# The MLP's last steps and the scan's first batch in one block, and a LoRA stage that keeps its turned tiles, in a float32 kernel on one core

## The chip, the core and the metric

The kernel runs on one core of a Trainium2 chip. The metric is the device time of one execution in microseconds (us); less is better. Five engines work beside each other, each through its own list of instructions in order: TensorE (PE: matmuls, with PEld its weight loads), VectorE (DVE), ScalarE (ACT), GpSimd (POOL) and SyncE (SP), which here only issues DMAs. They wait for one another through semaphores. Sums of matmuls land in PSUM, everything else lies in SBUF; both have 128 partitions.

## What is computed

Four layers over x of 8 x 256 tokens of 512 values, each with a layer norm in front, a layer norm behind and a residual sum:

```python
x = x + ln(mlp(ln(x)))       # silu(x Wg), smaller half of each row by |.| set to 0, times (x Wu), times Wd; I = 1376
x = x + ln(router(ln(x)))    # top 8 of 64 experts: x * sum(w) + w @ expert_bias
x = x + ln(scan(ln(x)))      # selective scan, per batch of 256 tokens
x = x + ln(lora(ln(x)))      # x W^T plus gated LoRA: top 2 of 8 experts, capacity by counts over all tokens

def scan(h):
    x, z = split(h @ in_proj)                     # 1024 channels each
    xc = silu(conv_b + sum_k conv_w[k] * shift(x, k))      # K = 4 taps
    dt_r, B, C = rmsnorm of the three parts of xc @ x_proj # 32, 16, 16
    dt = softplus(dt_r @ dt_proj + dt_bias)
    h_t = exp(dt_t * A) * h_(t-1) + dt_t * B_t * xc_t      # A = -exp(A_log), 16 states per channel
    return ((sum_n h * C + D * xc) * silu(z)) @ out_proj
```

## The kernel before

Three blocks follow one another, each with its own SBUF and PSUM tiles; a block starts when every engine has ended the one before.

**MLP and router** (`mlp_and_router`, tiles named a_...): 16 tiles of 128 tokens, software-pipelined in steps -2 to 18 (`SPAN`; 5 to 12 in a loop, the others written out). Step s searches the threshold of tile s on VectorE (`search`, then `activate`), projects tile s+1 on TensorE (`project`, L639), turns and projects down tile s (`turn_act_and_down`, L667 and L681), finishes the MLP's residual of tile s-1 (`residual`, `second_norm`), routes tile s-2 (`turn_x2` L648, `route` L658, `shift_logits`, `exponentials`, `choose`, `turn_dense` L699, `mix_experts` L705) and sums up tile s-3 (`make_mix`, `add_mix` L318, store L244). The last projection is in step 14; steps 15 to 18 only drain. Each engine's order within a step is that of its `step` function: TensorE takes turn_x2, gate, route, up, count_open, turn and down, turn_dense, turn_x, mix_experts; ScalarE takes the copy for route, gate and up, the exponentials, the copies of the turned act, the copy of denseT (L601); VectorE takes search, make_mix and statistics, shift_logits, the two normed outputs, residual, activate, second_norm, choose.

**Scan** (`selective_scan`, tiles c_...): 8 batches of 256 tokens. A table of 32 slots per batch (`PLAN`) sets the order: in each slot one group of four states of one 128-channel block goes through decay (ScalarE, L1081), input product (GpSimd, L1024), scan and product (VectorE, L1198 and L1200) and sum (TensorE, L1293), and beside it a task of the *next* batch's front (norm, turn, x, conv, ssm, z, dt) or the last batch's output runs. ScalarE runs its main work two slots ahead and GpSimd three (`AHEAD`), and some tasks come one slot later on ScalarE (`BEHIND`). Before batch 0 one round of slots runs with the front alone (`one(lambda d: -1 + d, ...)`). At the block's start SyncE loads x_in of batch 0 and ten small tensors and then out_proj (L932 to L943), GpSimd makes constants (L996 to L1011), ScalarE loads a table and takes the exponential of A_log (L1070), VectorE negates it (L1187) and spreads the convolution's taps over diagonals (`conv_diag`, 32 instructions, L1224). B and C of a batch are written to DRAM and read back as rows spread over all partitions (`share_rows`, L959 and L969). x_in of batch 1 is asked for in slot 0 of batch 0 (`norm` on SyncE, L932), and VectorE's `norm` waits for it between the first scan of batch 0 and the second.

**Gated LoRA** (`gated_lora`, tiles d_...): 16 tiles. The first round norms each tile (L1613), turns it (L1788, copy to xnT L1742) and takes gate hidden and lora_A (L1804). Since xnT has two places, the second round norms and turns each tile again (`renormalise`, `turn_again`, `move_x_again`), takes the main matmuls (L1822), and adds the LoRA part (L1831 turn, L1836) once the gates' counts over all tokens are known. `AHEAD = 3`: main runs three tiles ahead of lora, in four banks. Then VectorE norms and adds (L1715 to L1726), GpSimd takes the inverse root (L1585), SyncE stores.

Of the kernel before, what the change touches and what calls it, by code (L numbers as in the profile page):

```python
# [11 lines left out]
P = 128  # L12
F32 = mybir.dt.float32
I32 = mybir.dt.int32
ALU = mybir.AluOpType
# [66 lines left out]
def mlp_and_router(nc, io, next_weights, x_in_dram, x_out_dram):  # L82
# [22 lines left out]
    with ExitStack() as ctx:  # L105
        def sb(name, shape, dt=F32):
            return ctx.enter_context(nc.sbuf_tensor("a_" + name, shape, dt))

        def bank(name):
            return ctx.enter_context(nc.psum_tensor("a_" + name, [P, 512], F32))  # L110

        def sem(name):
            return ctx.enter_context(nc.semaphore("a_" + name))
# [10 lines left out]
        x_in = sb("x_in", [P, 2, H])  # L124
        x_res = sb("x_res", [P, 2, H])
        x_out = sb("x_out", [P, 2, H])
        xn = sb("xn", [P, H])
        xnT = sb("xnT", [P, 2, HC, P])
        gate = sb("gate", [P, 2, I])
        mag = sb("mag", [P, 2, I])  # L130
# [3 lines left out]
        signs = sb("signs", [P, I])  # L134
        sign_sum = sb("sign_sum", [P, 1])
        up = sb("up", [P, 2, I])
        work = sb("work", [P, I])
        act = sb("act", [P, IC * P])
        actT = sb("actT", [P, IC, P])
        mix_normed = sb("mix_normed", [P, H])  # L140
        normed = sb("normed", [P, H])
        x_mid = sb("x_mid", [P, 2, H])
        xn2 = sb("xn2", [P, 2, H])
        xn2T = sb("xn2T", [P, HC, P])
        mix = sb("mix", [P, H])
# [10 lines left out]

# [22 lines left out]
        take = sb("take", [P, 1], I32)  # L179

# [7 lines left out]
        gate_in = [sem(f"gate_in{j}") for j in range(NC)]  # L188
        up_in, down_in, router_in = sem("up_in"), sem("down_in"), sem("router_in")
        consts_ready = sem("consts_ready")  # L190
        x_loaded = [sem(f"x_loaded{j}") for j in range(2)]
        res_loaded = [sem(f"res_loaded{j}") for j in range(2)]
        stored = [sem(f"stored{j}") for j in range(2)]
        vars_ready, rstds_ready = sem("vars_ready"), sem("rstds_ready")
        mid_var, mid_rstd = sem("mid_var"), sem("mid_rstd")
        mix_normed_ready = sem("mix_normed_ready")
        xn_ready = sem("xn_ready")
        xnT_done, xnT_copied = sem("xnT_done"), sem("xnT_copied")
        mm_done, mm_moved = sem("mm_done"), sem("mm_moved")
        mag_ready, guess_parts, guess_ready = sem("mag_ready"), sem("guess_parts"), sem("guess_ready")  # L200
        counting, product_ready = sem("counting"), sem("product_ready")
        open_ready, open_counted = sem("open_ready"), sem("open_counted")
        act_ready = sem("act_ready")
        actT_done, actT_copied = sem("actT_done"), sem("actT_copied")
        down_done, down_read = sem("down_done"), sem("down_read")
        x_mid_ready = sem("x_mid_ready")
        xn2_ready = sem("xn2_ready")
        xn2T_done, xn2T_copied = sem("xn2T_done"), sem("xn2T_copied")
# [3 lines left out]
        x_ready = sem("x_ready")  # L212
        dve_order = sem("dve_order")
        pace = sem("pace")
        block = ctx.enter_context(nc.Block())
        SPAN = (-2, 5, (TILES - 8) // 2, TILES + 2)
        assert TILES % 2 == 0 and TILES >= 10

# [1706 lines left out]
```

## Time and profile before

| what | value |
|---|---|
| median of three runs | 1874.33 us (1872.75 to 1877.02) |
| the profiled execution's own time | 1874.61 us |
| its span in the profile | 1872.8 us |
| TensorE busy | 1668.4 us, 89% |
| VectorE busy | 1500.1 us, 80% |
| ScalarE busy | 977.7 us, 52% |
| GpSimd busy | 885.7 us, 47% |
| mean granted clock of TensorE | 0.962 |

The span is cut into 40 slices of 46.8 us on the page; the first thirteen hold the MLP, slices 14 to 36 the scan, the last four the LoRA stage. Times in rows are counted from the span's start. A granted clock of 1.00 is TensorE's full 2.4 GHz, 0.50 is 1.2 GHz; between them a window mixes the two.

### The profile page before, as it was taken

What the parts mean: (1) busy time and instruction counts of PE and PEld (TensorE: products, weight loads), DVE (VectorE), ACT (ScalarE), POOL (GpSimd) and SP (SyncE); (2) the same over time, 40 slices, a digit from 0 to 9 for tenths busy, and PEclk for the clock granted to TensorE, in tenths of its full rate; (3) what the DMA queues carried; (4) which work ended last, traced back from release to release, by engine and by line L of the source; (5) the groups of instructions that cost most, each with busy time, mean ns of one, the idle gap of its engine ahead of it and who ended that gap; (6) DMA issues with size and microseconds to landing.
All of it is one profiled execution on the core that took longest, in us unless ns stands there. A gap on an engine that the chain in (4) does not pass through costs nothing. (4 is left out here: it accounts for less than half of the span.)

```text
span 1872.8 us, 21996 instructions
## 1 busy us (share of the span) xinstructions
PE 1668.4 (89%) x6290; PEld 1112.6 (59%) x6290; DVE 1500.1 (80%) x2277; ACT 977.7 (52%) x2002; POOL 885.7 (47%) x684
## 2 busy tenths in 40 slices
PE   8999999999964779989999999999899999674997
PEld 3454454444432558768767677777687677442743
DVE  4778877878873159999899898998898999994455
ACT  3234343343320368678677676686786776550311
POOL 1111111111111057768777677777677777770111
PEclk9999999999986899999999999999999999997989
DMA  8001000000000220300300301102103003003101
GB/s 305 23 12 34 18 25 28 17 18 29 12 17 17 67 102 1 114 1 1 124 1 1 125 1 71 55 1 91 36 1 124 1 1 114 1 1 124 36 34 57
DMA packets 40013, 86.01 MB, mean 46 GB/s; under 512 B 8337, under 2 KB 9617, under 8 KB 39889
## 3 DMA queue, kind: packets, MB, share of 16 engines
q1 hardware_dynamic: 39888, 84.60, 13.0%
q8 instruction: 48, 0.79, 0.2%
q14 instruction: 77, 0.62, 0.1%
HBM read 71.75 MB, written 12.85 MB: 45 GB/s over the span
## 5 line engine op out<-in xcount | busy, mean ns | idle before, releaser
L1024 POOL TENSOR_TENSOR c_state<-c_dtx,c_B_all 128x1024 f32<-128x1024 f32 x256 | 602.2, 2358 | 125.9 <-PE c_y L1293 124.4
L1198 DVE TENSOR_TENSOR_SCAN c_decay<-c_decay,c_state 128x1024 f32<-128x1024 f32 x256 | 586.4, 2290 | 37.6 <-POOL c_state L1024 14.3
L1293 PE MATMUL c_y<-c_state,c_ident 128*128 128x256 f32 x2048 | 494.7, 386 | 55.1 <-DVE c_state L1200 54.8
L1081 ACT ACTIVATE c_decay<-c_dt,c_A_neg 128x256 f32<-128x256 f32 x1024 | 426.8, 464 | 213.2 <-DVE c_state L1200 210.7
L1293 PEld LDWEIGHTS c_y<-c_state,c_ident 128*128 128x128 f32 x2048 | 388.0, 192 | 146.1 <-DVE c_state L1200 67.9
L1200 DVE TENSOR_TENSOR c_state<-c_decay,c_C_all 128x1024 f32<-128x1024 f32 x256 | 313.4, 1224 | 8.8
L1322 PE MATMUL c_front<-c_xnT,c_in_proj 128*128 128x256 f32 x992 | 240.6, 388 | 6.3 <-ACT c_z L1138 3.6
L1322 PEld LDWEIGHTS c_front<-c_xnT,c_in_proj 128*128 128x128 f32 x992 | 185.3, 191 | 49.5 <-issue 17.3
L681 PE MATMUL a_down_bank<-a_w_down,a_actT 128*128 128x512 f32 x352 | 164.1, 616 | 4.3 <-ACT a_actT L595 4.3
L639 PE MATMUL a_mm<-a_w_gate,a_xnT 128*128 128x512 f32 (+1 forms) x384 | 153.4, 556 | 3.3 <-DMA a_w_gate<-w_gate 1.9
L639 PE MATMUL a_mm<-a_w_up,a_xnT 128*128 128x512 f32 (+1 forms) x384 | 155.1, 554 | 0.0
L303 POOL TENSOR_TENSOR a_rstd<-a_var_eps,a_minus_half 128x3 f32<-128x3 f32 x21 | 18.0, 855 | 272.7 <-DVEq L507 272.7
L1037 POOL TENSOR_TENSOR c_dt<-c_dt,c_soft 128x256 f32<-128x256 f32 x64 | 46.5, 727 | 167.2 <-ACTq L1176 167.1
L1337 PE MATMUL c_front<-c_padded,c_conv_diag 128*128 128x256 f32 x448 | 107.7, 383 | 17.7 <-ACT c_padded L1116 17.7
L297 POOL TENSOR_TENSOR a_up<-a_gate,a_up 128x688 f32<-128x688 f32 x32 | 52.8, 1650 | 148.9 <-DVEq L393 125.8
L639 PEld LDWEIGHTS a_mm<-a_w_gate,a_xnT 128*128 128x128 f32 x384 | 72.8, 193 | 77.2 <-issue 65.2
L681 PEld LDWEIGHTS a_down_bank<-a_w_down,a_actT 128*128 128x128 f32 x352 | 66.8, 197 | 80.7 <-issue 77.1
L1385 PE MATMUL c_back<-c_out_proj,c_z 128*128 128x512 f32 x240 | 113.6, 598 | 0.0
L394 DVE TENSOR_SCALAR_CACHE_REDUCE a_work<-a_mag,a_place 128x1376 f32<-128x1376 f32 x64 | 105.4, 1646 | 6.4 <-DVE a_place L406 5.3
L639 PEld LDWEIGHTS a_mm<-a_w_up,a_xnT 128*128 128x128 f32 x384 | 70.7, 190 | 65.4 <-issue 54.0
L1337 PEld LDWEIGHTS c_front<-c_padded,c_conv_diag 128*128 128x128 f32 x448 | 84.2, 190 | 33.2 <-ACT c_padded L1116 21.8
L552 ACT ACTIVATE a_gate<-a_mm 128x512 f32<-128x512 f32 (+1 forms) x48 | 26.6, 553 | 97.7 <-PE a_mm L639 97.7
(244 smaller groups left out, 1869.4 us busy)
## 6 DMA issues: line engine op xcount, KB each, us to landing
c_B_all<-bc_rows SPq DMA_DIRECT2D x32, 512.0 KB, 7.8
c_C_all<-bc_rows SPq DMA_DIRECT2D x32, 512.0 KB, 8.5
a_x_in<-x SPq DMA_DIRECT2D x16, 256.0 KB, 2.7
c_in_proj<-in_proj SPq DMA_DIRECT2D x2, 2048.0 KB, 15.7
a_x_res<-x SPq DMA_DIRECT2D x16, 256.0 KB, 2.7
x_after_router<-a_x_out SPq DMA_DIRECT2D x16, 256.0 KB, 2.1
c_x_in<-x_after_router SPq DMA_DIRECT2D x8, 512.0 KB, 3.8
c_x_res<-x_after_router SPq DMA_DIRECT2D x8, 512.0 KB, 3.7
```

Source lines behind the costliest of these rows:

```text
L297: nc.gpsimd.tensor_tensor(up[:, t.parity, cols], gate[:, t.parity, cols], up[:, t.parity, cols], ALU.mult).then_inc(product_ready, 1)
L394: after(V.tensor_scalar(work[:], m, at[:, 0:1], 0.0, ALU.is_le, ALU.add, accum_out=at[:, 1:2]))
L639: last = T_.matmul(mm[(first + j) % 2][:, 0:b - a], xnT[:, t.parity, c, :], w[:, c, a:b], start=(c == 0), stop=(c == HC - 1))
L681: last = T_.matmul(down_bank[:, 0:H], actT[:, c, :], w_down[:, c, :], start=(c == 0), stop=(c == IC - 1))
L1024: X.tensor_tensor(state[:, g, :].rearrange("p (n l) -> p n l", n=GN), a, B_all[:, parity, g * GN:(g + 1) * GN, :], ALU.mult).then_inc(inpu ...
L1081: last = A.activation(decay[g % 2][:, n, :], dt[:, j % 2, :], ACT.Exp, scale=A_neg[:, j, g * GN + n:g * GN + n + 1])
L1198: V.tensor_tensor_scan(hidden, hidden, state[:, g, :], 0.0, ALU.mult, ALU.add).then_inc(scanned, 1)
L1200: V.tensor_tensor(state[:, g, :], hidden, C_all[:, parity, g * GN:(g + 1) * GN, :].rearrange("p n l -> p (n l)"), ALU.mult)\
L1293: last = T_.matmul(y_bank[j % 2][:, 0:L], ident[:], state[:, g, n * L:(n + 1) * L], start=(g == 0 and n == 0), stop=(g == G - 1 and n == G ...
L1322: last = T_.matmul(bank[:, k * L:(k + 1) * L], in_proj[:, c, col:col + P], xnT[:, c, :], start=(c == 0), stop=(c == HC - 1))
L1337: last = T_.matmul(bank[:, k * L:(k + 1) * L], conv_diag[:, 2 * i + k, tap, :], padded[:, i % 2, k, tap:tap + L], start=(tap == 0), stop=( ...
L1385: last = T_.matmul(bank[:, 0:H], z[:, parity, j, k * P:(k + 1) * P], out_proj[:, j, :], start=(j == 0), stop=(j == DC - 1))
```

## The change

**MLP and scan in one block.** Both functions now return their five per-engine programs instead of opening a block, and `_program` opens one block for both. The MLP's tiles are laid out in another order and its SBUF space is given back before the scan's tiles are laid over it, so that what the scan's front needs early lies over memory that the MLP has finished with; waits (`before...`) guard each reuse. `EARLY` cuts the front round of 32 slots (batch 0's norm, turn, x, conv, ssm, z, dt) into pieces that `aside` calls between the parts of the MLP's steps 14 to 17 on every engine; slots 29 to 31 (`LATE`) follow after the MLP. The set-up of the scan (loads, table, A_neg) goes into step 14's "last" place. The taps go from VectorE (32 instructions of 128x128) to GpSimd (8 of 128x512). x_proj and dt_proj are loaded in step 15, out_proj after all of the MLP's stores. GpSimd's constants of the scan stand at the kernel's start.

**LoRA.** xnT has 16 places, so the second norm, turn and copy of each tile go; main takes the kept tile. turn_bank 0 becomes a fifth bank for main, `AHEAD` is 4, and all loops over tiles are written out.

```diff
+    EARLY = {(-1, "last"): range(0, 2), (0, "first"): range(2, 12), (0, "second"): range(12, 16),
+             (0, "third"): range(16, 20), (1, "first"): range(20, 22), (1, "second"): range(22, 25),
+             (1, "third"): range(25, 26), (1, "last"): range(26, 27), (2, "first"): range(27, 28),
+             (2, "second"): range(28, 29)}
+    LATE = range(29, SLOTS)
+        def first_projection(self, slots):
+            if slots[0] == 0:
+                self.set_up()
+            self.one(lambda d: -1 + d, 1, False, False, True, slots)
+
+        def aside(self, tile, place):
+            if not tile.looped and (tile.n - before.tiles + 1, place) in EARLY:
+                self.first_projection(EARLY[tile.n - before.tiles + 1, place])
...
     # MLP, tensor(): step
         turn_x2(tile(-2))
+        aside(tile(0), "first")
         project(tile(1), w_gate, 0, range(NC))
         route(tile(-2))
         project(tile(1), w_up, NC, range(NC - 1))
         count_open(tile(0))
         project(tile(1), w_up, NC, range(NC - 1, NC))
+        aside(tile(0), "second")
         turn_act_and_down(tile(0))
+        aside(tile(0), "third")
         turn_dense(tile(-2))
         turn_x(tile(2))
         mix_experts(tile(-2))
+        aside(tile(0), "last")
...
     # MLP, scalar(): step
         move_xn2T(tile(-2))
+        aside(tile(0), "first")
         gate_part(tile(1))
         up_part(tile(1), range(0, 1))
         exponentials(tile(-2))
         up_part(tile(1), range(1, NC))
+        aside(tile(0), "second")
         move_actT(tile(0))
+        aside(tile(0), "third")
         move_denseT(tile(-2))
         move_xnT(tile(2))
+        aside(tile(0), "last")
...
     # MLP, vector(): "first" ahead of search, "second" ahead of activate, "third" and "last" behind choose
     # MLP, sync(): "first" ahead of the loads, the other three behind store_x
     # MLP, gpsimd(): "first" ahead of gate_up, "second" ahead of inverse_root_mid, the others behind it
...
     # scan, scalar() and vector()
+        def set_up():
+            A.preload_act_table_set(exp_and_ln)
+            act.wait_ge(A_in, 16)
+            A.activation(A_neg[:], A_neg[:], ACT.Exp).then_inc(A_ready, 1)
+        def set_up():
+            dve.wait_ge(A_ready, 1)
+            V.tensor_scalar(A_neg[:], A_neg[:], -1.0, -1e-30, ALU.mult, ALU.min).then_inc(A_ready, 1)
...
     # scan, gpsimd()
+        def spread_taps(t, n):
+            b, _ = t
+            if isinstance(b, int) and b == 0:
+                first_use(pool, t)
+                pool.wait_ge(*before.gate_weights_read)
+                pool.wait_ge(consts_ready, 10)
+                for j in range(DC):
+                    X.tensor_tensor(conv_diag[:, j, :, :],
+                                    ident[:].rearrange("p (o n) -> p o n", o=1).to_broadcast([P, K, P]),
+                                    conv_w[:, j, :].rearrange("p (k o) -> p k o", o=1).to_broadcast([P, K, P]),
+                                    ALU.mult).then_inc(diag_ready, 1)
...
     # scan, sync()
+        def load_out_projection():
+            for t in range(before.tiles):
+                sp.wait_ge(*before.tile_stored(t))
             sp.dma_start(out_proj[:], ...).then_inc(out_proj_in, 16)
...
     # _program
+        def _(sp):
+            run, load_out_projection, finish = scan.sync(sp)
+            mlp.sync(sp, run.aside)
+            load_out_projection()
+            run.rest()
+            finish()
...
     # gated_lora
-        xnT = sb("xnT", [P, 2, HC, P])
+        xnT = sb("xnT", [P, TILES, HC, P])
+        main_bank = out_bank + turn_bank[:1]
-        AHEAD = 3
+        AHEAD = 4
-            def turn_again(t, k):
...
             def second(t, k):
                 turn_tmp(t + 1, k + 1)
                 lora(t, k)
-                turn_again(t + AHEAD + 1, k + AHEAD + 1)
-                main(t + AHEAD, k + AHEAD)
+                main(t + AHEAD)
```

## Rows read from the trace of the kernel before

**Rows 1.** Windows: from:to, length, busy us (and count) of each engine, TensorE's clock, DMA share.
```profile
...
540.00:550.00 10.00, 3.00 (x16) 1.80 (x16) 9.11 (x28) 0.60 (x2) 0.00 (x0) 0.72 0.00 0
656.00:658.00 2.00, 0.00 (x0) 0.00 (x0) 0.00 (x0) 1.99 (x3) 0.00 (x0) 1.00 0.00 0
...
```

**Rows 2.** Timeline of TensorE, end of the MLP: start, length, engine, line, operation, count, idle before.
```profile
...
528.12 1.09 PE L667 MATMUL a_tp<-a_ident,a_act 128*128 128x128 f32 x8
...
539.45 0.27 PE L699 MATMUL a_pick_bank<-a_ident,a_dense 128*64 128x128 f32 x1
...
542.45 1.10 PE L658 MATMUL a_pick_bank<-a_router_w,a_xn2T 128*128 128x64 f32 x8 [0.68 <-ACT a_xn2T L581]
...
558.84 1.97 PE L667 MATMUL a_tp<-a_ident,a_act 128*128 128x128 f32 x8 [9.38 <-DVEq L467]
560.78 5.74 PE L681 MATMUL a_down_bank<-a_w_down,a_actT 128*128 128x512 f32 x8
...
573.31 1.12 PE L705 MATMUL a_mix_bank<-a_expert_b,a_denseT 64*128 64x512 f32 x2 [0.35 <-ACT a_denseT L601]
...
```

**Rows 3.** Timeline of VectorE, from search of tile 15 to the second scan.
```profile
...
530.71 0.06 DVE L383 MEMSET a_lo<- 128x2 f32 x1 [0.26 <-DVE a_dense L487]
...
547.95 0.22 DVE L422 SCALAR_TENSOR_TENSOR a_open_row<-a_above,a_rank,a_many 128x1 f32<-128x1 f32 x1
...
612.90 0.23 DVE L1187 TENSOR_SCALAR c_A_neg<-c_A_neg 128x128 f32<-128x128 f32 x1 [9.19 <-ACT c_A_neg L1070]
...
675.30 2.30 DVE L1198 TENSOR_TENSOR_SCAN c_decay<-c_decay,c_state 128x1024 f32<-128x1024 f32 x1 [10.71 <-POOL c_state L1024]
...
682.00 0.69 DVE L1208 BATCH_NORM_STATS2 c_stat<-c_x_in 128x6 f32<-128x512 f32 x1 [3.15 <-DMA c_x_in<-x_after_router]
...
684.76 2.30 DVE L1198 TENSOR_TENSOR_SCAN c_decay<-c_decay,c_state 128x1024 f32<-128x1024 f32 x1 [0.26 <-ACT c_decay L1081]
...
```

**Rows 4.** Timelines of ScalarE and GpSimd around the two stages' border.
```profile
...
539.75 0.26 ACT L601 COPY a_denseT<-a_pick_bank 64x128 f32<-64x128 f32 x1 [5.64 <-PE a_pick_bank L699]
...
607.83 1.28 ACT L1068 ACT_TABLE_LOAD   x1 [10.46 <-PEq L105]
612.55 0.31 ACT L1070 ACTIVATE c_A_neg<-c_A_neg 128x128 f32<-128x128 f32 x1 [3.44 <-DMA c_A_neg<-A_log]
...
603.97 1.26 POOL L318 TENSOR_TENSOR a_x_out<-a_x_mid,a_mix_normed 128x512 f32<-128x512 f32 x1 [1.07 <-DVEq L517]
```

**Rows 5.** Timeline of TensorE, the scan stage's batch 0.
```profile
...
618.07 1.09 PE L1310 MATMUL c_front<-c_ident,c_x_in 128*128 128x128 f32 x4 [18.57 <-ACT c_x_in L1090]
...
631.99 3.62 PE L1322 MATMUL c_front<-c_xnT,c_in_proj 128*128 128x256 f32 x16
636.37 3.69 PE L1337 MATMUL c_back<-c_padded,c_conv_diag 128*128 128x256 f32 x16 [0.76 <-issue]
...
```

**Rows 6.** Timeline of SyncE's queue; then DMA issues: count, KB each, us to landing.
```profile
...
671.48 0.39 SPq L932 DMA_DIRECT2D c_x_in<-x_after_router  x1
...
c_out_proj<-out_proj SPq DMA_DIRECT2D x1, 2048.0 KB, 8.9
...
```

**Rows 7.** LoRA stage: timeline of TensorE, then the chain of waits (start, length, engine, line).
```profile
...
1781.15 1.11 PE L1788 MATMUL d_turn<-d_ident,d_xn 128*128 128x128 f32 x4
1783.13 5.54 PE L1822 MATMUL d_out<-d_ffn_w,d_xnT 128*128 128x512 f32 x8 [0.87 <-ACT d_xnT L1742]
...
1805.66 0.44 PE d_turn L1788 x4
1806.10 3.44 PE d_out L1822 x8
1809.54 0.11 PE d_turn L1831
1809.65 0.86 PE d_out L1836 x2
...
1859.88 0.55 POOL d_out_rstd L1585
...
1863.81 0.54 POOL d_out_rstd L1585
...
```

More of the change, by code:

```diff
@@ L1178, in _, with main @@
-            batches("act", act, main, {
-                "norm_apply": norm_apply, "out_scale": out_scale, "turn": turn, "x": x_part, "conv": conv_part, "z": z_part, "silu_z": silu_z,
-                "ssm": ssm_square, "ssm_mean": ssm_root, "dt": softplus})
-        @block.vector
-        def _(dve):
-            V = nc.vector
-            after, along, _, restart = in_order(dve, dve_order)
+        def main(t, j, g):
+            b, _ = t
+            q = b * (DC * G) + (j * G + g)
+            if g == 0:
+                act.wait_ge(dt_ready, (b * DC + j) * 3 + 3)
+            if isinstance(b, int) and b == 0 and j == 0 and g == 0:
+                act.wait_ge(A_ready, 2)
+                act.wait_ge(*before.mix_read)
+            wait(act, weighed, q - 1)
+            for n in range(GN):
+                last = A.activation(decay[g % 2][:, n, :], dt[:, j % 2, :], ACT.Exp,
+                                    scale=A_neg[:, j, g * GN + n:g * GN + n + 1])
+            last.then_inc(decay_ready, 1)
@@ new lines, in conv_part @@
+        def conv_part(t, i):
+            b, parity = t
+            first_use(act, t)
+            bank_full(b, ("conv", i))
+            wait(act, y_ready, (b - 1) * DC)
+            bank = side_bank(b, ("conv", i))
+            for k in range(2):
+                j = 2 * i + k
+                last = A.activation(xc[:, parity, j, :], bank[:, k * L:(k + 1) * L], ACT.Silu,
+                                    bias=conv_b[:, j:j + 1])
+            last.then_inc(front_read, 1)
+            A.preload_act_table_set(exp_and_ln)
@@ new lines, in out_apply @@
+        def out_apply(t, k):
+            b, _ = t
+            dve.wait_ge(out_normed, b * TC + k + 1)
+            dve.sem_inc(pace, 1)
+            normed = out_bank(b, k)[:, 0:H]
+            if k == 0:
+                dve.wait_ge(res_loaded, b * 16 + 16)
+            after(V.tensor_tensor(x_res[:, k, :], normed, x_res[:, k, :], ALU.add))
+            dve.sem_inc(out_read, 1)
+            dve.sem_inc(x_ready, 1)
+        return Batches("dve", dve, main, {
+            "norm": norm, "norm_apply": norm_apply,
+            "ssm_apply": ssm_apply,
+            "y": skip_y, "out": out, "out_scale": out_scale, "out_apply": out_apply, "end": restart}, set_up)
```

2105 lines of the change are left out of this document (1047 added, 1058 removed).

## Prediction, made before the changed kernel ran

> **What bounds the kernel now.** I read the page first (TensorE busy for 89% of the span, so only a stretch where it is not busy can give much), then its forty slices, which show two soft places: one around 540 to 700 us, one in the LoRA stage after 1720 us. Then I cut these into windows and read each engine's timeline there.
>
> In the first place the MLP drains. The last block of matmuls of the steady loop ends near 543.6, and TensorE is then busy for 3.00 us of the ten from 540 at a granted clock of 0.72 [rows 1], that is, some 5.6 us at the lower level of 1.2 GHz; between the MLP and the scan it is idle for 18.57 us on end [rows 5]. The MLP's last sum ends at 605.23 [rows 4]. The scan stage then loads, norms, turns and projects its batch 0 alone: the first turn starts at 618.07 [rows 5], the first scan at 675.30 and the second at 684.76 [rows 3]. From the second scan on VectorE runs scans back to back, and I take this point as the one that sets the rest: everything after it keeps its length, and what the change brings before the LoRA stage is the shift of 684.76.
>
> In the LoRA stage the chain of waits runs through TensorE for most tiles: one tile costs 0.44 (turn again) + 3.44 (main) + 0.11 + 0.86 (LoRA) = 4.85 us [rows 7].
>
> **Part 1, batch 0 inside the MLP's last steps.** EARLY puts its slots between pieces of steps 14 to 17. I follow the chain through the engines' orders, on before's clock.
>
> - Step 14, "last". VectorE's set_up waits for A_neg's exponential. Today VectorE starts search(15) at 530.71 [rows 3]. But ScalarE reaches set_up only behind denseT(12), which ends at 540.01, since TensorE turns dense(12) at 539.45, behind down(14) [rows 2, 4]. With the table load (1.28) and the exponential (0.31) [rows 4] A_neg is there at 541.7. Queued behind VectorE's wait stands search(15). From A_neg to the first turn takes 618.07 - 612.90 = 5.2 us today [rows 3, 5], so the turn starts at 546.9, and search(15) at 545.2, 14.5 late. It lasts 547.95 + 0.22 - 530.71 = 17.5 us [rows 3], to 562.7. The eight tap products that go to GpSimd have no row; the nearest is a 128x512 sum at 1.26 [rows 4], 10.1 in all, against 6.4 us that VectorE is rid of. Bounds are 8 and 16 us. They run from 544.9 to 555, each pair before its convolution, and only the gate-up product of tile 15 stands behind them, which is due at 575. I cost them at nothing; without that cover it would be 10 us. The ten small loads on SyncE take 5.7 us (607.8 to 613.5) and pass ahead of the residual load of tile 15, due after 590: nothing either.
> - Step 15, "first". Two turns, projections 0 and 1 and convolutions 0 and 1 take 618.07 to 640.06, 22.0 us, with the restart at the low clock in it [rows 5]. TensorE restarts after a similar idle spell here, so I take it as it is: 568.9. Route(13) (1.10 [rows 2]) now stands behind it and ends at 570.0, where VectorE has waited since 565.4. From these logits to act_ready VectorE needs 7.6 us today (551.25 to the turn at 558.84 [rows 2]); act(15) is ready at 577.3, 18.5 late.
> - "Second". Projection 2 (3.6 [rows 5]) to 573.9, then a wait of 1.8 us because ScalarE does convolution 1's Silu with two table loads before it copies projection 2, then convolution 2 (3.7) to 579.4. Turn and down(15) at full clock take 539.45 - 528.12 = 11.3 us [rows 2], to 590.7; the 13.9 us of today had 5.74 for the first eight at the low clock [rows 2].
> - "Third". Projection and convolution 3, 8.2 us with the copy between, to 598.9. Dense(13) and mix(13): 600.7, against 574.43 today [rows 2], 26.2 late.
> - Steps 16 to 18. Today the MLP needs 605.23 - 574.43 = 30.8 us from here. Added on the path: the wait for convolution 3's Silu (3.0), the x_proj matmuls (3.6, priced by the sixteen of 256 columns [rows 5]), the mean and its roots, z 0 and half of z 1 and z 2, about 13 us. Given back: part of this lies in gaps in which TensorE waits for VectorE (7 to 9 us today), and mixes and routes run at full clock. I come to 37.8 us, so the last sum ends at 638.5, 33.2 late.
>
> Gaps of TensorE at 601 to 604 and at 609 to 614.7 in this chain may be long enough for the clock to fall: after 543.6 it fell within a microsecond or two, by the 0.72 of that window, while a gap of 2 us from 656 left it at 1.00 [rows 1]. I charge one fall. A restart costs about 3 us: eight down matmuls 5.74 instead of 3.67 and as much again for the small ones [rows 2]. With it the last sum ends at 641.5.
>
> - The hand-over. The store lands about 2.4 us later, 643.9. SyncE waits for all stores, issues out_proj, which took 8.9 us to land [rows 6], and behind it load_x(1), another 1.3 us: 654.1. Today that load was issued at 671.48 and held VectorE until 682.00 [rows 3, 6]. By now the first scan (about 644) is done. What is late next is the same as today: VectorE's norm of batch 1, 2.76 us before the second scan [rows 3]. The second scan starts at 657.1, 27.7 us earlier than 684.76.
>
> **Part 2, the LoRA stage.** The first round is unchanged, since TensorE sets its pace; the three mains before the hidden turns lie in the time in which TensorE waits for the hidden norm. After the gates, turn 2 (1.11) and the wait for its copy (0.87) in front of main go [rows 7]: 1.9 us, bounds 1.1 and 2.0. After that, before: 13 periods of 4.85, one without a turn, and three tiles at VectorE's 3.93 (1863.81 - 1859.88 [rows 7]); after: 12 periods of 4.41 and four tiles at 3.93. 62.6 + 11.8 against 52.9 + 15.7: 5.8 us less. VectorE's own 3.93 lies under 4.41, so TensorE stays the bound until main 15; then VectorE's serial chain is late next. Removed norms (0.55) and copies (0.59) lie beside it: nothing. Written out loops: nothing, as the chain shows no gap at a loop's turn. Together 7.7 us; bounds 5 and 10.
>
> **The sum.** 1874.61 - 27.7 - 7.7 = 1839.2 us against the profiled execution's own time; this is 0.28 over the median 1874.33 of three, which I neglect. The start of the kernel gets some 1.7 us of GpSimd's constants in front; today the first projection waits 1.95 us for its weights, so I cost it at nothing (bound 2). With the bounds: clock 6 us either way, hand-over 2, ScalarE's order 3, LoRA 2.5, which gives 1831 to 1848 for this case.
>
> **A rule beside it.** The row shows the clock at 0.72 in the window in which TensorE ran dry [rows 1]. The Trainium skill, page "TensorE: Matmul & The Clock Gate", section "HAM oscillation — how this bites in real kernels", says that waits between groups of matmuls can put the engine back to the low clock every time. By the rule the spells in steps 15 to 18 would each cost a restart.
>
> **Rivals.**
> - *The clock falls in every gap.* For it: the idle 543.6 to 558.8 ended with the first eight matmuls at 5.74. Against it: a gap of 2 us among the scan's projections left the clock at 1.00 [rows 1]. Three restarts instead of one: 1839.2 + 6 = 1845.
> - *The parts run one after another.* The change would then not do what it says: each piece laid into the MLP's steps pushes them by its whole length, for every engine works in order and many pieces wait on three engines. Left is what the block's end and start cost, 605.23 to 618.07 = 12.8 us [rows 4, 5], and the LoRA part: 1854. For it: search(15) stands 11 us behind an exponential. Against: TensorE has 40 idle us in 544 to 618 to fill.
> - *LoRA brings nothing*, VectorE setting its pace there as one more tile is left for its chain: 1847. Against: 3.93 is under 4.41.
> - *All goes better*: no fall at all, and the load behind out_proj overlaps it: 1831.
> - *Slower than before.* TensorE stays at 1.2 GHz through the merged stretch because no piece is long. Its work there is about 75 us, of which some 13 are slow in my sum already; the rest takes 1.6 to 1.8 times as long (5.74 to 3.67 [rows 2], and 8 more like it), 44 us more: 1883. It decides from 35 us on, that is when four fifths of the stretch are slow. Against: in today's down(15) only the first of its two stretches is slow, 5.74 of 13.9 us.
>
> **How the numbers follow.** Forecast 0.55, clock in every gap 0.15, one after another 0.12, LoRA nothing 0.05, better 0.08, slower 0.04, and 0.01 for no change. A difference under 0.2% (3.7 us) is what a measurement can't tell from none. Faster 0.95, same 0.01, slower 0.04. The range 1829 to 1853 holds the forecast's own, the clock rival and most of the better case; outside lie the slower case and most of the serial one.
>
> **What would show it.** VectorE should be idle from 530.5 to about 541.7, ended by ScalarE's A_neg; the first turn at 547; route(13) behind convolution 1 near 569; down(15) ended near 591; the last sum at 638 to 642; the second scan at 654 to 660 right behind a norm that waited for x_in. In the LoRA stage a period of 4.41 and four tiles of 3.93 at the end. I am wrong if TensorE shows the low clock for over 15 us between 550 and 640, or if ScalarE's table loads, not TensorE, end most waits there.

## The result, and the profile after

| | before | after |
|---|---|---|
| median of four runs | 1873.83 us (1872.75 to 1877.02) | 1841.68 us (1838.9 to 1844.9) |
| profiled span | 1872.8 us | 1839.7 us |
| TensorE busy | 1668.4 us | 1669.6 us |
| mean granted clock | 0.962 | 0.963 |

The ratio is 0.9823, 95% interval 0.9805 to 0.9841: 33 us faster (30 to 37). The forecast was 1839.2 us with a range of 1829 to 1853. TensorE is busy for as long as before (1669.6 against 1668.4 us), although the LoRA part takes 64 small matmuls off it (6290 before, 6226 after); what went is its idle time, 204 us before and 170 after.

Before the rows are compared, one thing has to be taken off. The profiled execution of after runs ahead of the one of before by 3 us already in the middle of the MLP, in the steady loop that the change doesn't touch. The last turn of the MLP before the first piece of the scan stage shows it, in TensorE's timeline of before:

```profile
541.12 0.66 PE L648 MATMUL a_xt_bank<-a_ident,a_xn 128*128 128x128 f32 x4
```

and VectorE's third scan, the first one of the even run of scans:

```profile
688.64 2.30 DVE L1198 TENSOR_TENSOR_SCAN c_decay<-c_decay,c_state 128x1024 f32<-128x1024 f32 x1 [0.26 <-DVE c_shift L1217]
```

In after the same turn starts at 538.16, and in the fourteen kernels profiled for this study it stands anywhere from 538.2 to 542.9, with no order by kernel: twelve of the fourteen share the code that leads up to this turn and still cover that whole range. I take the 3 us for a matter of the execution, not of the change. So I add 2.96 us to a time of after to set it on the clock of before, and I judge kernels by the **merged stretch**, from this turn to the third scan: 688.64 - 541.12 = 147.5 us before, 659.95 - 538.16 = 121.8 us after, 25.7 us less. The forecast for this part was 27.7. The 33.1 us between the two spans are then 3.0 from the start, 25.7 from this stretch, 5.8 from the LoRA stage (157.9 and 152.1 us from the scan's last residual add to the end), less 1.4 in between (1026.3 and 1027.7 us). So the pair of spans comes nearer to the forecast than its two parts do.

TensorE's timeline of after (start, length, engine, line, operation, count, idle before with what ended it):

```profile
538.16 0.66 PE L659 MATMUL a_xt_bank<-a_ident,a_xn 128*128 128x128 f32 x4
544.52 1.09 PE L1398 MATMUL c_front<-c_ident,c_x_in 128*128 128x128 f32 x4 [5.70 <-ACT c_x_in L1183]
...
565.70 1.00 PE L669 MATMUL a_pick_bank<-a_router_w,a_xn2T 128*128 128x64 f32 x8
...
573.22 3.69 PE L1425 MATMUL c_back<-c_padded,c_conv_diag 128*128 128x256 f32 x16 [2.75 <-ACT c_padded L1209]
...
596.51 1.12 PE L716 MATMUL a_mix_bank<-a_expert_b,a_denseT 64*128 64x512 f32 x2 [0.35 <-ACT a_denseT L609]
...
601.09 6.12 PE L1439 MATMUL c_front<-c_xc,c_x_proj 128*64 128x256 f32 x16 [2.87 <-issue]
...
609.90 0.61 PE L1448 MATMUL c_front<-c_rms,c_group_mean 64*64 64x256 f32 x2 [1.66 <-ACT c_rms L1245]
614.43 6.33 PE L1410 MATMUL c_front<-c_xnT,c_in_proj 128*128 128x256 f32 x16 [3.92 <-DVEq L1323]
...
629.66 3.47 PE L1410 MATMUL c_front<-c_xnT,c_in_proj 128*128 128x256 f32 x8 [1.77 <-ACT c_z L1233]
633.80 0.27 PE L710 MATMUL a_pick_bank<-a_ident,a_dense 128*64 128x128 f32 x1 [0.68 <-DVEq L493]
```

The 18.57 us in which TensorE stood still between the two stages [rows 5] are gone; the first turn now has 5.70 us of idle time before it and comes at 547.5 on before's clock (forecast 546.9). Up to the mix of tile 13 (597.6 at its end, 600.6 on before's clock, forecast 600.7) the chain goes as foretold. Behind it three pieces are slow: sixteen matmuls took 6.12 and 6.33 us instead of the 3.6 of the same shapes, eight took 3.47 instead of 1.99. The windows of after name the reason, the granted clock in the third column from the end:

```profile
600.00:605.00 5.00, 3.91 (x10) 2.18 (x11) 0.42 (x3) 2.26 (x4) 0.85 (x1) 0.50 0.00 0
605.00:610.00 5.00, 3.35 (x17) 2.16 (x16) 1.15 (x4) 0.71 (x3) 0.00 (x0) 0.89 0.00 0
...
615.00:620.00 5.00, 5.00 (x14) 3.99 (x13) 1.26 (x8) 0.00 (x0) 0.00 (x0) 0.52 0.64 156
```

VectorE's timeline of after:

```profile
538.71 0.23 DVE L1283 TENSOR_SCALAR c_A_neg<-c_A_neg 128x128 f32<-128x128 f32 x1 [11.22 <-ACT c_A_neg L1161]
...
549.68 1.67 DVE L409 SCALAR_TENSOR_TENSOR a_hi<-a_place,a_far,a_hi 128x2 f32<-128x2 f32 x1
...
564.57 0.22 DVE L427 SCALAR_TENSOR_TENSOR a_open_row<-a_above,a_rank,a_many 128x1 f32<-128x1 f32 x1
...
653.75 0.69 DVE L1304 BATCH_NORM_STATS2 c_stat<-c_x_in 128x6 f32<-128x512 f32 x1 [6.71 <-DMA c_x_in<-x_after_router]
...
656.07 2.30 DVE L1294 TENSOR_TENSOR_SCAN c_decay<-c_decay,c_state 128x1024 f32<-128x1024 f32 x1 [0.26 <-DVE c_var_eps L1306]
659.95 2.30 DVE L1294 TENSOR_TENSOR_SCAN c_decay<-c_decay,c_state 128x1024 f32<-128x1024 f32 x1 [0.26 <-DVE c_shift L1313]
```

The wait for A_neg is there, 11.22 us. Search(15) runs from 543.0 to 564.8, 21.8 us instead of the 17.5 of before [rows 3]: operations like the one at 549.68, otherwise 0.22 us, take up to 1.67. At the end the second scan is held by the load of batch 1's x_in, issued behind out_proj.

GpSimd's and SyncE's timelines of after:

```profile
541.71 8.03 POOL L1117 TENSOR_TENSOR c_conv_diag<-c_ident,c_conv_w 128x512 f32<-128x512 f32 x8
549.70 1.63 POOL L299 TENSOR_TENSOR a_up<-a_gate,a_up 128x688 f32<-128x688 f32 x1
...
639.66 1.26 POOL L320 TENSOR_TENSOR a_x_out<-a_x_mid,a_mix_normed 128x512 f32<-128x512 f32 x1 [1.07 <-DVEq L523]
```

```profile
643.12 0.39 SPq L1012 DMA_DIRECT2D c_out_proj<-out_proj  x1
643.63 0.50 SPq L986 DMA_DIRECT2D c_x_in<-x_after_router  x1
```

The last sum ends at 640.92, 643.9 on before's clock, against 605.23 before. In the LoRA stage, TensorE's timeline of after, and the chain of waits at its end:

```profile
1748.37 5.91 PE L1903 MATMUL d_gate<-d_gw,d_hidT 32*128 32x8 f32 x32 [0.67 <-ACT d_hidT L1827]
1754.21 6.47 PE L1867 MATMUL d_out<-d_ffn_w,d_xnT 128*128 128x512 f32 x8
1760.52 0.59 PE L1908 MATMUL d_count<-d_chosen,d_ones 128*128 128x256 f32 x2
```

```profile
1814.21 0.54 POOL d_out_rstd L1666
...
1818.61 0.55 POOL d_out_rstd L1666
...
1826.94 0.56 POOL d_out_rstd L1666
...
1830.87 0.54 POOL d_out_rstd L1666
```

Turn and copy in front of main [rows 7] are gone, the period is 1818.61 - 1814.21 = 4.40 us (forecast 4.41) and the last tiles are 3.93 apart, as forecast.

### The profile page after: what moved, and what is told of

Same layout as the page of the kernel before. It is cut to its first block and busy times, and to the rows that moved or that the text cites. A ratio compares the mean times of both kernels' runs of the same rounds, so it can differ in the third digit from the quotient of the medians.

```text
span 1839.7 us, 21453 instructions
## 1 busy us (share of the span) xinstructions
PE 1669.6 (91%) x6226; PEld 1113.6 (61%) x6226; DVE 1495.0 (81%) x2229; ACT 967.9 (53%) x1986; POOL 891.6 (48%) x692
## 5 line engine op out<-in xcount | busy, mean ns | idle before, releaser
L1378 PE MATMUL c_y<-c_state,c_ident 128*128 128x256 f32 x2048 | 501.4, 389 | 58.7 <-DVE c_state L1296 56.7
L1378 PEld LDWEIGHTS c_y<-c_state,c_ident 128*128 128x128 f32 x2048 | 392.3, 194 | 151.7 <-DVE c_state L1296 66.2
L1410 PE MATMUL c_front<-c_xnT,c_in_proj 128*128 128x256 f32 x992 | 245.1, 393 | 9.5 <-ACT c_z L1233 4.7
L1127 POOL TENSOR_TENSOR c_dt<-c_dt,c_soft 128x256 f32<-128x256 f32 x64 | 46.6, 728 | 117.0 <-ACTq L1271 116.8
```

The costliest lines, as they stand in the source:

```text
L1378: last = T_.matmul(y_bank[j % 2][:, 0:L], ident[:], state[:, g, n * L:(n + 1) * L], start=(g == 0 and n == 0), stop=(g == G - 1 and n == G ...
L1410: last = T_.matmul(bank[:, k * L:(k + 1) * L], in_proj[:, c, col:col + P], xnT[:, c, :], start=(c == 0), stop=(c == HC - 1))
```

## Experiments

All were timed beside the kernel before. "Merged stretch" is as above (147.5 before, 121.8 after), from the profiled execution of each; "LoRA" is from the scan's last residual add to the end of the span.

| kernel | ratio to before | 95% interval | merged stretch | LoRA |
|---|---|---|---|---|
| the change | 0.9823 | 0.9805 to 0.9841 | 121.8 | 152.1 |
| lora_alone | 0.9962 | 0.9948 to 0.9975 | 146.6 | 149.1 |
| block_alone | 0.9862 | 0.9842 to 0.9882 | 122.4 | 154.8 |
| aneg_late | 0.9793 | 0.9776 to 0.9809 | 116.2 | 151.6 |
| taps_memset | 0.9814 | 0.9792 to 0.9836 | 119.0 | 151.4 |
| taps_vector | 0.9858 | 0.9843 to 0.9873 | 125.5 | 150.7 |
| x_first | 0.9813 | 0.9797 to 0.9830 | 117.7 | 148.3 |
| busy_gaps | 0.9842 | 0.9828 to 0.9855 | 122.9 | 148.3 |
| busy_sized | 0.9789 | 0.9769 to 0.9808 | 117.0 | 151.4 |
| z_back | 0.9818 | 0.9801 to 0.9835 | 121.9 | 146.2 |
| route_first | 0.9792 | 0.9769 to 0.9814 | 115.0 | 146.3 |
| best1 | 0.9754 | 0.9737 to 0.9772 | 110.6 | 147.4 |
| best2 | 0.9709 | 0.9693 to 0.9726 | 105.1 | 147.4 |

### The two parts apart

**lora_alone**: the kernel before with the new `gated_lora`.

> The kernel before with only the LoRA stage changed. If the two parts add up, it gives back what the trace of the changed kernel shows between the last residual add of the scan and the end, 157.9 against 152.1 us: about 5.8 us, 1868 us, a ratio of 0.997. The prediction's own term was 7.7 us (1866 us). The rival that the LoRA edit is hidden or paid back by waits gives no change (1874 us).

**block_alone**: the changed kernel with the old `gated_lora`.

> The changed kernel with the LoRA stage of before: the merged block alone. If the parts add up it is 5.8 us over the changed kernel, 1847 to 1848 us, a ratio of 0.9855. The prediction's term for the block was 27.7 us (1846 us). A block that gains only through the LoRA stage's better start would stand at 1852 us or more.

Measured 0.9962 (7.1 us, 4.7 to 9.7) and 0.9862 (25.9 us, 22 to 30). The product of the two ratios is 0.9825 against 0.9823 for both: the parts add up. Both the 5.8 us that I expected from the pair of profiles and the forecast's 7.7 lie inside the first interval. One thing that makes profiles differ here is the time of the gate products. TensorE's timeline of lora_alone:

```profile
1770.47 4.06 PE L1805 MATMUL d_gate<-d_gw,d_hidT 32*128 32x8 f32 x32 [0.66 <-ACT d_hidT L1729]
```

Eight of the fourteen profiled executions took 5.7 to 6.1 us for these 32 products (before and after among them), six took 3.7 to 4.1 (block_alone, with the old LoRA stage, among them). One pair of profiles can't settle a term of 2 us. Sorted by the gates, the old LoRA stage against the new one (without the split of best1 and best2) is 157.9 against 150.7 to 152.1 us where they were slow, and 154.8 against 146.2 to 149.1 where they were quick: 5.8 to 7.2 and 5.7 to 8.6 us.

### VectorE's wait for A_neg

**aneg_late**

```diff
     # scan, vector()
-        def set_up():
+        def negate_A():
             dve.wait_ge(A_ready, 1)
             V.tensor_scalar(A_neg[:], A_neg[:], -1.0, -1e-30, ALU.mult, ALU.min).then_inc(A_ready, 1)
...
     # ssm_apply; set_up is no longer handed on
+            if isinstance(b, int) and b == 0:
+                negate_A()
```

> The changed kernel, but VectorE negates A just before the first B and C rows are scaled, not before the first batch is normed, so it no longer waits 11 us for ScalarE's exponential. Theory: the wait is worth only what TensorE waits for the first turn; ScalarE, not VectorE, then sets it (its exponential ends at 538.7, the two norm activations follow), so the first turn moves from 544.5 to about 540.5 and all behind it with it: 4 us less, 1837.5 us. Search(15) starts near 532 and is over before TensorE's first piece. Rival one: VectorE's queue is the bound, the whole 11 us come back (1831 us). Rival two: TensorE's chain regains nothing, since a later wait (the routing of tile 13, the clock) takes the time: 1841 us, no change.

The stretch is 5.6 us shorter, and the ratio is 0.9793 against 0.9823 (5.6 us, between 1 and 10). TensorE's timeline of aneg_late at the first turn:

```profile
542.55 0.66 PE L659 MATMUL a_xt_bank<-a_ident,a_xn 128*128 128x128 f32 x4
544.62 0.63 PE L1400 MATMUL c_front<-c_ident,c_x_in 128*128 128x128 f32 x4 [1.41 <-ACT c_x_in L1183]
```

The idle time ahead of the first turn fell from 5.70 to 1.41 us, 4.3 us, as the first theory says, and since VectorE was now early, the wait ahead of convolution 2 fell from 2.75 to 1.62. Another 0.7 us is no gain of the edit: the x_proj product ran at the low clock for less of its time (5.32 us instead of 6.12). An 11 us wait in VectorE's queue was worth some 5 us, not 11: ScalarE's exponential held the norm anyway.

### GpSimd's tap products

**taps_memset**

```diff
-                    X.tensor_tensor(conv_diag[:, j, :, :],
-                                    ident[:].rearrange("p (o n) -> p o n", o=1).to_broadcast([P, K, P]),
-                                    conv_w[:, j, :].rearrange("p (k o) -> p k o", o=1).to_broadcast([P, K, P]),
-                                    ALU.mult).then_inc(diag_ready, 1)
+                    X.memset(conv_diag[:, j, :, :], 0.0).then_inc(diag_ready, 1)
```

> The changed kernel, with GpSimd's eight tap products over two inputs replaced by eight memsets of the same 128x512 places (the taps are then zero: the convolution is left out of what is computed). Theory: the small VectorE operations of search(15) that took 1.0 to 1.7 us each instead of 0.22 us waited for GpSimd's two-input operations; search(15) goes from 21.8 us back to about 17.5 us, and since TensorE's piece ends only 1 us ahead of VectorE, the total moves by 1 us at most (1840.5 to 1841.7 us). Rival: the stretch comes from something else (ScalarE's or TensorE's accesses, semaphores), and search(15) stays at 21 us or more.

The taps are then zero, so this kernel leaves the convolution out. Search(15) takes 18.5 us. All but one of the operations that were stretched are back at 0.21 to 0.23 us. The one left stands in VectorE's timeline of taps_memset:

```profile
547.44 1.23 DVE L406 SCALAR_TENSOR_TENSOR a_place<-a_short,a_slope,a_place 128x1 f32<-128x1 f32 x1
```

and GpSimd's, of the same kernel:

```profile
543.27 3.79 POOL L1117 MEMSET c_conv_diag<- 128x512 f32 x8
547.02 1.64 POOL L299 TENSOR_TENSOR a_up<-a_gate,a_up 128x688 f32<-128x688 f32 x1
```

It ends at 548.67, GpSimd's product at 548.66. In after the operation at 549.68 ends at 551.35 and GpSimd's product at 551.33. So here a small VectorE operation of two tensors in SBUF lasts until GpSimd's running product is over, while the eight memsets beside it cost nothing. That is what the Trainium skill says on the page "SBUF — State Buffer", section "Who interferes with whom": a VectorE instruction with two SBUF inputs contends with a GpSimd instruction that reads SBUF, not with one that only writes. The stretch was 2.8 us shorter, where I had expected 1 at most. Of it 1.5 us lie ahead of the x_proj product; the rest is that the two slow pieces took 5.17 and 5.85 us here instead of 6.12 and 6.33, which the edit doesn't explain. The ratio's interval overlaps that of after, so that this is worth something for the total is read from the trace alone.

**taps_vector**: 32 `V.tensor_scalar` of 128x128 behind c_shift on VectorE, as before, and none on GpSimd.

> The changed kernel, with the 32 tap products back on VectorE (one step of the change undone). Theory: 32 of 0.2 us put search(15) 6.4 us later, and the search itself is shorter by the 3.5 us that GpSimd's tap products cost it, so VectorE is done near 567.5 instead of 564.8 and the activation of tile 15 comes 2 to 3 us later: 1843.5 us. Rival one: GpSimd's products are free (what the prediction charged), the undoing costs the whole 6.4 us: 1848 us. Rival two: VectorE is so far off the path that nothing changes: 1841 us.

The stretch grew by 3.7 us, and the ratio from 0.9823 to 0.9858 (6.6 us, about 4 each way). The products took 6.36 us on VectorE and the search took 17.4 us again, so that VectorE's top-8 of tile 15 starts only 1.3 us later in the stretch (566.28 - 540.79 against 562.40 - 538.16). The total lost more: TensorE's timeline of taps_vector shows convolution 2 waiting longer and then running slow.

```profile
577.10 5.38 PE L1434 MATMUL c_back<-c_padded,c_conv_diag 128*128 128x256 f32 x16 [3.49 <-ACT c_padded L1209]
```

The move of the taps was right, by 3.7 us in the stretch and 6.6 by the ratio, although it wasn't free.

### TensorE's clock in the gaps

**busy_gaps**

```diff
+        def keep_busy(bank, count):
+            for n in range(count):
+                T_.matmul(bank[:, 0:L], in_proj[:, n % HC, 0:P], xnT[:, n % HC, :], start=True, stop=True)
...
     # ssm_part, batch 0, k == 0, ahead of the wait for convolution 3
+                bank_free(b, ("ssm", 0))
+                keep_busy(side_bank(b, ("ssm", 0)), 10)
     # project, batch 0, z 0, ahead of its wait
+                keep_busy(back_bank, 14)
```

> The changed kernel, with idle TensorE time ahead of two pieces filled with matmuls whose result nobody reads: 10 of 128x256 ahead of the x_proj product (idle 2.9 us in the changed kernel's trace) and 14 ahead of the first z projection (idle 3.9 us). Theory: each of the two pieces ran at the lower clock because TensorE had stood still ahead of it; with the gaps filled the x_proj product takes 3.7 us instead of 6.1, the first z projection 3.6 instead of 6.3, and the total falls by about 5 us: 1836.5 us. Rival one: the clock is set by something else (it falls there anyhow), the pieces keep 6 us and the total stays or grows by what the filling matmuls delay. Rival two: the pieces get short, but the time is lost again in the waits behind them (1840 us or more).

TensorE's timeline of busy_gaps:

```profile
601.85 4.48 PE L1392 MATMUL c_front<-c_xnT,c_in_proj 128*128 128x256 f32 x20
606.26 3.67 PE L1449 MATMUL c_front<-c_xc,c_x_proj 128*64 128x256 f32 x16
...
613.16 8.00 PE L1392 MATMUL c_back<-c_xnT,c_in_proj 128*128 128x256 f32 x28
621.00 3.62 PE L1417 MATMUL c_front<-c_xnT,c_in_proj 128*128 128x256 f32 x16
```

Both pieces run at full speed, but I had sized the filling wrongly: a matmul in float32 shows as two in the trace, so ten of them are 4.48 us in a gap of 2.87. What the clock gave, the filling took back, and nothing was won (0.9842, an interval that overlaps that of after). **busy_sized** is the same with 6 and 7.

> As busy_gaps, but with 6 and 7 filling matmuls instead of 10 and 14. In busy_gaps each took 0.45 us at the full clock, so they ran 1.4 us and about 4 us past the moment at which the next piece could have started; both pieces behind them ran at the full clock (3.67 and 3.62 us). Theory: with fillings of 2.7 and 3.2 us the pieces still run at the full clock and nothing is pushed back, so the 5 us come through: 1836.5 us. Rival: what the faster pieces give back is lost in the next gap (the route of tile 14, the exponential, the second normalisation) and the total stays at 1840 to 1842 us.

The ratio is 0.9789 and the stretch 4.8 us shorter. TensorE's timeline of busy_sized:

```profile
603.84 3.67 PE L1449 MATMUL c_front<-c_xc,c_x_proj 128*64 128x256 f32 x16 [0.24 <-ACT c_xc L1221]
...
614.74 3.69 PE L1417 MATMUL c_front<-c_xnT,c_in_proj 128*128 128x256 f32 x16 [0.70 <-DVEq L1323]
...
627.33 1.99 PE L1417 MATMUL c_front<-c_xnT,c_in_proj 128*128 128x256 f32 x8 [1.77 <-ACT c_z L1233]
631.48 0.27 PE L710 MATMUL a_pick_bank<-a_ident,a_dense 128*64 128x128 f32 x1 [2.15 <-DVEq L493]
```

and its clock by windows was 1.00 from 598 to 624. So the two falls cost 6.12 - 3.67 + 6.33 - 3.69 = 5.1 us, and filling the idle time ahead of the pieces took both away. The third piece is quick too (1.99 us for 3.47), but this brings nothing: TensorE then waits 2.15 us for VectorE's dense weights of tile 15 instead of 0.68, and 3.47 + 0.68 and 1.99 + 2.15 are the same. The Trainium skill, "TensorE: Matmul & The Clock Gate", section "HAM oscillation — how this bites in real kernels", tells of waits between groups of matmuls that put the engine back to the low clock each time. The traces agree for the waits of 2.87 and 3.92 us. They don't agree for every wait: behind one of 1.77 us the clock was low in after and full here.

### Real work into the gaps

**z_back**

```diff
     # side_bank
+        if first and task[0] == "z":
+            return back_bank if task[1] % 2 == 0 else front_bank
     # bank_free, batch 0, z 0: wait for convolution 3 alone; z_part: ScalarE waits until the B and C rows are read
```

> The changed kernel, with the first batch's first z projection in the other PSUM bank, so that it needn't wait until VectorE has read the B and C rows out of the bank of the x_proj product (TensorE idle 3.9 us, then 6.3 us at the lower clock). Theory: the projection runs inside that wait, the second one behind it, 4 us off the end for the wait and up to 2.7 us more if the clock holds: 1835 to 1837.5 us. Rival: the dense weights of tile 14, ready at 616.7 on VectorE, or ScalarE's copies take the place of the wait: 1840 us.

No change (0.9818, stretch 121.9). TensorE's timeline of z_back:

```profile
612.57 3.72 PE L1415 MATMUL c_back<-c_xnT,c_in_proj 128*128 128x256 f32 x16
618.99 0.39 PE L710 MATMUL a_pick_bank<-a_ident,a_dense 128*64 128x128 f32 x1 [2.71 <-DVEq L493]
619.73 2.07 PE L716 MATMUL a_mix_bank<-a_expert_b,a_denseT 64*128 64x512 f32 x2 [0.35 <-ACT a_denseT L609]
```

The projection ran in the gap at full speed, then TensorE waited 2.71 us for the dense weights of tile 14, and the clock fell there instead: mix 2.07 us for 1.12. The rival held: the wait moved.

**route_first**

```diff
-    EARLY = {..., (1, "first"): range(20, 22), (1, "second"): range(22, 25), ...}
+    EARLY = {..., (1, "first"): range(20, 21), (1, "second"): range(21, 25), ...}
```

> The changed kernel, with the routing product of tile 14 ahead of the x_proj product on TensorE instead of behind it. In the changed kernel TensorE idles 2.9 us ahead of the x_proj product (ScalarE's Silu with its table load), and behind it ScalarE's square of the product, done at 607.1, starts at 609.4 only, because the exponentials of tile 14 stand ahead of it on ScalarE and wait for VectorE and for that routing product. Theory: the routing fits into the idle stretch, the exponentials are over before the x_proj product is, and the first z projection starts 3 us earlier (5 us if the shorter gap keeps the clock high): 1836.5 to 1838.5 us. Rival: ScalarE's chain just waits elsewhere and the total stays: 1841 us.

The ratio is 0.9792, the stretch 6.8 us shorter. TensorE's and then ScalarE's timeline of route_first:

```profile
600.12 1.83 PE L669 MATMUL a_pick_bank<-a_router_w,a_xn2T 128*128 128x64 f32 x8 [0.68 <-ACT a_xn2T L589]
602.32 6.01 PE L1439 MATMUL c_front<-c_xc,c_x_proj 128*64 128x256 f32 x16 [0.36 <-issue]
```

```profile
608.37 0.38 ACT L1245 ACTIVATE c_rms<-c_front 64x256 f32<-64x256 f32 x1 [4.39 <-PE c_front L1439]
```

The clock fell all the same (6.01 us) behind waits of only 0.68 and 0.36 us, and the routing between them already took 1.83 us instead of 1.10. So a long wait is not needed for the fall, and what exactly brings it about stays open. At this piece the gain is not the clock's: the square now starts right behind the product. From the turn ahead of the routing to the first z projection it is 611.26 - 598.79 = 12.5 us, against 614.43 - 597.56 = 16.9 in after: 4.4 us from the order on ScalarE and TensorE, in which my theory held. Another 2.6 came from that projection, which took 3.69 us behind a gap of only 1.76: the second fall didn't come. By the ratio the gain over after is 5.8 us, of which its interval leaves between 0 and 11.

### The load behind out_proj

**x_first**

```diff
     # load_out_projection
+            sp.wait_ge(front_done, TC)
+            load_x(1)
             sp.dma_start(out_proj[:], ...).then_inc(out_proj_in, 16)
     # norm: if b <= 1: return
```

> The changed kernel, with the second batch's x_in load queued on SP ahead of the 2 MB of out_proj instead of behind it. In the changed kernel's trace the second scan waits for that load (VectorE idle 6.7 us, load landed at 653.7). Theory: the load lands within about 4 us of its issue at 643.1, VectorE's stats start near 647.5 and the second scan near 650 instead of 656.1, 6 us less in all: 1835.5 us. Rival: another input of the second scan (a decay, a B row, TensorE's clock) is late too, and takes the place of the wait within a microsecond or two: 1840 us.

The wait for the load is gone and the second scan comes 5.5 us earlier in the stretch, but the third only 4.1; by the ratio, 0.9813, the gain isn't told from none. VectorE's timeline of x_first:

```profile
650.95 0.89 DVE L1308 TENSOR_SCALAR c_var_eps<-c_mean_var 128x2 f32<-128x2 f32 x1
...
655.57 1.56 DVE L1315 SCALAR_TENSOR_TENSOR c_shift<-c_mean_var,c_rstd 128x2 f32<-128x2 f32 x1
```

The next thing late is GpSimd again: c_shift, 0.15 us in after, takes 1.56 beside GpSimd's input products, and the third scan starts 0.26 us behind it, as in after. (The profile names ScalarE's decay for these 0.26 us.) The operation at 650.95 has one tensor input and is stretched as well, from 0.17 to 0.89 us, so two inputs aren't needed for it.

### All together

**best1** is after with aneg_late, busy_gaps, x_first, and in the LoRA stage:

```diff
-            main(3)
+            main(3, range(0, HC // 2))
             pe.wait_ge(chosen_ready, 1)
             T_.matmul(count_bank...).then_inc(counted, 1)
+            main(3, range(HC // 2, HC))
```

> The changed kernel with four edits: A negated later (4 us expected, and 4.9 of the ratio measured alone), the second x_in load ahead of out_proj (6 us), the two TensorE gaps filled (5 us), and in the LoRA stage the fourth main product cut in two halves around the count, so that the count doesn't wait for it (it waited 2.3 us). If they add up: 17 to 18 us less than the changed kernel, 1824 us. If two of them hide one another: about 1830 us.

1825.6 us, 0.9754: by the ratios 13 us under the change, less than the 17 to 18 added up. The filling is in it with 10 and 14, which alone had brought nothing. **best2** has aneg_late, route_first, z_back and the split, and loads x_in of batch 1 in step 16 and takes its statistics ahead of the first scan.

> The changed kernel with these edits together: A negated later (5.6 us measured by ratio), the routing of tile 14 first (3 to 5 us expected), the first z projection in the other bank (4 to 6 us), the second batch's x_in loaded during step 16 and its statistics taken before the first scan rather than after it (3.3 us measured for the load, 2.9 us more for the statistics), and the fourth main product of the LoRA stage cut in two around the count (2 us in the trace of best1). Added up: 21 to 25 us, 1817 to 1820 us. If ScalarE or VectorE becomes the next bound around the last MLP steps, 1822 to 1825 us, no better than best1 by more than 3 us.

1820.2 us (1818.3 to 1821.2), 0.9709: 2.9% under before and 1.2% under the change (0.9709 / 0.9823), the best of all. It stands at the slow end of what was expected, and its trace shows a new wait. VectorE's and GpSimd's timelines of best2:

```profile
643.85 2.17 DVE L1331 SCALAR_TENSOR_TENSOR c_shift<-c_mean_var,c_rstd 128x2 f32<-128x2 f32 x1 [2.13 <-POOL c_rstd L1114]
646.28 2.30 DVE L1302 TENSOR_TENSOR_SCAN c_decay<-c_decay,c_state 128x1024 f32<-128x1024 f32 x1 [0.26 <-DVE c_shift L1331]
```

```profile
642.98 0.71 POOL L1114 TENSOR_TENSOR c_rstd<-c_var_eps,c_minus_half 128x2 f32<-128x2 f32 x1
643.66 4.65 POOL L1108 TENSOR_TENSOR c_state<-c_dtx,c_B_all 128x1024 f32<-128x1024 f32 x2
```

The statistics were early, but the power on GpSimd stands behind two input products in its queue, and the shift then waits for the next product (it ends at 643.85 + 2.17 = 646.02, the first of GpSimd's two at 643.66 + 4.65 / 2 = 645.99). Putting the shift one scan later was not tried. What the split in the LoRA stage brings is read from the trace of best1 alone: from the end of the gates to the first LoRA product 1751.88 - 1742.55 = 9.3 us, against 1765.44 - 1754.28 = 11.2 in after, with the gates slow in both.

## Why the prediction was right, and where it missed

Times of after are on before's clock here (2.96 added).

- **A_neg's wait, first turn.** Forecast 546.9, seen 547.5. Right, and aneg_late shows what the wait is worth.
- **"I cost them at nothing" (the taps on GpSimd).** Wrong in its cover. They took 8.03 us (bounds 8 to 16), but the forecast looked only for work queued behind them on GpSimd, not for what VectorE does beside them: search(15) took 21.8 us instead of 17.5 and ended at 567.7 instead of 562.7. VectorE, which was to wait 4.6 us for routing(13), became the later of the two by about 1 us. What came through to TensorE is the wait ahead of convolution 2: 2.75 us for the 1.8 forecast, and 1.62 where the search was early (aneg_late).
- **Piece one, routing, down, third piece.** Routing(13) ended at 569.7 (570.0), down(15) at 591.0 (590.7), mix(13) at 600.6 (600.7). Small errors the other way (projection 0 took 5.31 us, 0.65 less) made up for the late search.
- **"I charge one fall."** This step failed. Up to the last sum there were three. The first two cost 6.12 - 3.67 + 6.33 - 3.69 = 5.1 us where 3 stood in the sum, and busy_sized gives them back. The third (3.47 - 1.99 us) ran beside VectorE's work for the dense weights and cost nothing. So this term gives 2.1 of the 2.4 us by which the last sum came late (643.9 for 641.5). The rival "the clock falls in every gap" was right on the number; its total of 1845 was too high, because it took 3 us for each of three where two counted, at 2.5 each. It wasn't every gap either: the product of the means at 609.90 stands behind 1.66 us of idle time and took the 0.61 us that it takes at full clock in busy_sized's trace.
- **"A restart costs about 3 us."** The working was loose: the small ones lose 1.97 - 1.09 = 0.9 us [rows 2], not as much again as the 2.1 of the eight, and the whole of turn and down(15) lost 13.85 - 11.33 = 2.5. The two falls that counted cost 2.5 and 2.6.
- **The hand-over.** From the last sum to the norm of batch 1 forecast 12.6, seen 653.75 - 640.92 = 12.8. The second scan at 659.0 against 657.1. Two slips in the working change nothing: 570.0 + 7.6 is 577.6 and not 577.3, and 654.1 + 2.76 is 656.9 and not 657.1.
- **LoRA.** Forecast 7.7, alone 7.1 (4.7 to 9.7). The period of 4.41 and the last distances of 3.93 are there. "1.9 us after the gates" was 0.8 in the profiled pair, where main 3 took 6.47 us at the low clock and held the count; from block_alone to x_first and to z_back, all with quick gates, it was 0.9 and 2.4. The period carries the gain.
- **"Everything after it keeps its length."** Nearly: from the third scan to the scan's last residual add it is 1026.3 us before and 1027.7 after, and 1024.9 to 1028.5 over all fourteen.
- **The total.** 1839.2 was forecast and 1841.7 measured. Of the difference 2.0 us are the merged stretch (25.7 for 27.7). That the one fall charged and the three seen end so close is luck: the third had no effect, and the late search was made up by small errors the other way.
- **Rivals.** block_alone refutes the parts running one after another (1854), and lora_alone the LoRA part bringing nothing. The slower case had asked for four fifths of the stretch at the low clock. By the windows of after (0.77 for 544 to 560, 1.00 and 0.98 to 600, 0.68 to 620, 0.82 to 641) it was about 29 of 97 us, a good part of it idle. From 550 to 640 the clock was 0.88, which is 2 x 0.12 x 90 = 22 us at the low level, over the 15 us that I had named as a sign of being wrong. The sign told of the missed step on the clock, and the total stood because the falls cost only 2.1 us over what was charged. Against the serial rival stood "40 idle us in 544 to 618"; TensorE was busy for 25.1 of these 74.0 us, so there were 49, which makes that argument stronger.

## What to carry to other kernels

Work moved into another stage's gaps can gain what the gaps hold, but new waits on the engine that sets the pace can also cost a restart of its clock, here 2.5 us each where TensorE had no slack. Put short independent work (here the routing) in front of a wait: it took 4.4 us off the path by letting ScalarE go on, though it didn't save the clock there. When an operation goes to GpSimd, look at what VectorE does in those microseconds, not only at what stands behind it in GpSimd's queue. And a small load that an early stage needs is worth placing ahead of a large one that is needed late.

## What the runs showed that I had not expected

- VectorE operations on one or two elements per partition, 0.15 to 0.22 us alone, took 0.5 to 2.2 us beside GpSimd products that read SBUF, and ended within 0.03 us of the end of such a product in the three places compared.
- The same TensorE gap of 2.87 or 2.88 us in seven kernels was followed each time by sixteen matmuls that took 5.2 to 6.5 us together (3.67 with the gap filled).
- The last part of the MLP starts up to 4.7 us earlier or later among the fourteen profiled executions, without an order by kernel, and the 32 gate products take 3.7 to 4.1 or 5.7 to 6.1 us. Two single profiles can't tell effects of this size; distances inside one profile and ratios over rounds can.
